# Normalising two chunks ahead in the first stage; a scan in PSUM, other program orders and fixed PSUM banks in the last

### Which function is being tuned?

```
xn = layernorm(x)
x  = x + attention16heads_rope(xn) + sigmoid(xr @ W_r) * (relu(xk @ W_k)**2 @ W_v)
         # xr, xk: mixtures of xn and xn shifted by one token
xn = layernorm(x)
q, k, v = xn @ Wq + bq, xn @ Wk + bk, xn @ Wv + bv           # 8 heads of 64
a  = softmax over heads of (sum_d q*k * scale)
state[t] = decay * state[t-1] + (1 - decay) * a[t] * v[t]    # over 2048 tokens
o  = (q * state + sigmoid(q * aug)) @ Wo + bo
x  = x + layernorm(o) + tanh(xn @ weight @ aux1 @ aux2 + bias)
```

### What does the change do?

First stage: VectorE normalises chunk c + 2 in step c, and mixes chunk c + 1 ahead of the gate of chunk c; TensorE transposes chunk c + 1 behind the values; ScalarE evacuates that behind the values, and GpSimd takes the difference ahead of its last rotation.

Last stage: every kind of item has its own PSUM bank. The scan, the product with q and the addition to the gate work on the bank that holds the transposed weights, on VectorE, two channel groups at a time; the last column of the state is copied out. The two normalisations of a step share one reciprocal root, and ScalarE applies it. The order of TensorE, ScalarE and GpSimd changes: the output projection of chunk c - 1 comes at the end of step c, the gate and the next attention's high part come early.

```diff
-        state = [sb(f"state{p}", [P, IT, CH]) for p in range(2)]
+        state = sb("state", [P, IT])
...
         def step1(c, more):
-            return ([("qk", c, j) for j in range(4)] + [("v", c, 0), ("v", c, 1), ("fk", c, 0), ("fk", c, 1),
-                    ("r", c, 0), ("r", c, 1)] + [("t", c + 1, 0), ("t", c + 1, 1)] * more
-                    + [("fv", c, 0), ("fv", c, 1)])
+            return ([("qk", c, j) for j in range(4)] + [("v", c, 0), ("v", c, 1)]
+                    + [("t", c + 1, 0), ("t", c + 1, 1)] * more
+                    + [("fk", c, 0), ("fk", c, 1), ("r", c, 0), ("r", c, 1), ("fv", c, 0), ("fv", c, 1)])
...
+        def step3(c, before, more):
+            return ([("q", c, j) for j in range(IT)] + [("op", c + 1, 0), ("op", c + 1, 1)] * more
+                    + [("k", c, j) for j in range(IT)] + [("v", c, 0), ("lg", c, 0), ("v", c, 1), ("lt", c, 0)]
+                    + [("v", c, 2), ("f", c, 0), ("f", c, 1), ("v", c, 3)] + [("t", c + 1, 0), ("t", c + 1, 1)] * more
+                    + [("aw", c, j) for j in range(IT)] + [("wo", c - 1, 0), ("wo", c - 1, 1)] * before)
+        bank3 = {"q": (0, 1, 2, 4), "op": (1, 0), "k": (2, 4, 3, 1), "lg": (4,), "lt": (6,), "v": (5, 0, 5, 0),
+                 "f": (1, 2), "t": (3, 2), "aw": (6, 1, 3, 5), "wo": (4, 2)}
...
 # TensorE, first stage
                     by_token(banks, ("v", c, pair), pair, xn_t[p], w_v, DT, 1)
+                if there(segment, c + 1):
+                    xn_transposes(banks, turn, c + 1)
                 pe.wait_ge(mix_ready, turn * NC + (c + 1))
...
-                if there(segment, c + 1):
-                    xn_transposes(banks, turn, c + 1)
                 pe.wait_ge(kact_ready, turn * NC + (c + 1))
...
 # ScalarE, last stage
+            def normalise2(dst, src, i):
+                for t in range(TT):
+                    last = nc.scalar.activation(dst[:, t, :], src[:, t, :], ACT.Identity,
+                                                bias=nt2[:, 1, i, t:t + 1], scale=nt2[:, 0, i, t:t + 1])
+                return last
...
                 if c >= 1:
                     output_hi(turn, c - 1)
+                if there(segment, c + 2):
+                    attention_hi(turn, c + 2)
+                for j in range(IT):
+                    last = nc.scalar.activation(gate2[:, j, :], q2[p][:, j, :], ACT.Tanh, scale=half_aug[:, j:j + 1])
+                last.then_inc(gate2_ready, 1)
...
+                keep_values(0)
+                if c >= 2:
+                    output_normal(turn, c - 2)
                 act.wait_ge(lgs_ready, turn * NC + (c + 1))
                 nc.scalar.activation(aw[:, :, :], aw[:, :, :], ACT.Exp).then_inc(ex_ready, 1)
+                if there(segment, c + 1):
+                    residual_normal(turn, c + 1)
...
 # VectorE, first stage
+                if there(segment, c + 2):
+                    norm(turn, c + 2)
                 if there(segment, c + 1):
-                    norm(turn, c + 1)
+                    mix(turn, c + 1)
...
-                if there(segment, c + 1):
-                    mix(turn, c + 1)
...
 # VectorE, last stage
+            def scan_heads(banks, turn, c, j0):
+                done = turn * (IT * NC) + (IT * c + j0)
+                pair = range(j0, j0 + 2)
+                dve.wait_ge(v2_ready, turn * (2 * NC) + (2 * c + j0 // 2 + 1))
+                for j in pair:
+                    held = banks.arrived(("aw", c, j))
+                    v.tensor_tensor(held, v2[:, j, :], held, ALU.mult).then_inc(vaw_ready, 1)
+                for i, j in enumerate(pair):
+                    held = banks.arrived(("aw", c, j))
+                    dve.wait_ge(vaw_ready, done + (i + 1))
+                    start = 0.0 if c % NC == 0 else state[:, j:j + 1]
+                    v.tensor_tensor_scan(held, decay[:, j:j + 1].to_broadcast([P, CH]), held, start,
+                                         ALU.mult, ALU.add).then_inc(state_ready, 1)
+                for i, j in enumerate(pair):
+                    held = banks.arrived(("aw", c, j))
+                    dve.wait_ge(state_ready, done + (i + 1))
+                    v.tensor_copy(state[:, j:j + 1], held[:, CH - 1:CH]).then_inc(state_kept, 1)
+                for i, j in enumerate(pair):
+                    held = banks.arrived(("aw", c, j))
+                    dve.wait_ge(state_kept, done + (i + 1))
+                    v.tensor_tensor(held, held, q2[c % 2][:, j, :], ALU.mult).then_inc(qs_ready, 1)
+                for i, j in enumerate(pair):
+                    held = banks.arrived(("aw", c, j))
+                    dve.wait_ge(qs_ready, done + (i + 1))
+                    v.scalar_tensor_tensor(o2[:, j, :], held, 1.0, gate2[:, j, :],
+                                           ALU.add, ALU.add).then_inc(banks.free(("aw", c, j)), 1)
...
-                if c >= 2:
-                    output_norm()
-                if there(segment, c + 1):
-                    residual_norm(banks, turn, c + 1)
+                roots([0] * there(segment, c + 1) + [1] * (c >= 2))
...
+                scan_heads(banks, turn, c, 0)
+                if c >= 1:
+                    take_output(banks, turn, c - 1)
+                scan_heads(banks, turn, c, 2)
+                dve.drain().then_inc(o2_full, 1)
...
 # GpSimd, last stage
-                for j in range(IT):
-                    pool.wait_ge(state_ready, turn * (IT * NC) + (IT * c + j + 1))
-                    last = g_.tensor_tensor(o2[:, j, :], q2[c % 2][:, j, :], state[c % 2][:, j, :], ALU.mult)
-                last.then_inc(qs_ready, 1)
```

More of the change, by code:

```diff
@@ L136, in build @@
         aw_wide = sb("aw_wide", [P, TT, INNER])
-        aw_small = sb("aw_small", [P, 3, TT])
+        aw_small = sb("aw_small", [P, TT])
         z2 = sb("z2", [P, TT, D])
         f2 = [sb(f"f2{p}", [P, TT, D]) for p in range(2)]
-        stats2 = sb("stats2", [P, TT, 6])
-        mv2 = sb("mv2", [P, TT, 2])
-        nt2 = sb("nt2", [P, TT])
+        stats2 = [sb(f"stats2{i}", [P, TT, 6]) for i in range(2)]
+        mv2 = sb("mv2", [P, 2, TT, 2])
+        nt2 = sb("nt2", [P, 2, 2, TT])
         second.close()
@@ L225, in build, with __init__, lay @@
         class Ring:
[L226 to L234, removed]
+            def __init__(self, used, bank, head, loop, tail, turns):
+                used = list(used)
+                def lay(items):
+                    place = {}
+                    for x in items:
+                        n = bank(x, sum(used))
+                        place[x] = (n, used[n])
+                        used[n] += 1
+                    return place
+                self.place = {"head": lay(head)}
+                before = list(used)
+                self.place["loop"] = lay(loop)
+                self.rounds = [n - m for n, m in zip(used, before)]
+                used = [m + turns * n for n, m in zip(self.rounds, before)]
+                self.place["tail"] = lay(tail)
+                self.used = used
@@ L243, in build @@
         SEG1 = {"head": [], "loop": [0, 1, 2, 3], "tail": [0, 1, 2, 3]}
-        ring1 = Ring(0, [("t", 0, 0), ("t", 0, 1)], sum((step1(c, True) for c in SEG1["loop"]), []),
+        ring1 = Ring([0] * NRING, lambda x, k: k % NRING, [("t", 0, 0), ("t", 0, 1)], sum((step1(c, True) for c in SEG1["loop"]), []),
                      sum((step1(c, c < 3) for c in SEG1["tail"]), []), TURNS)
[L247 to L252, removed]
+        def step3(c, before, more):
[3 more added lines that the diff above has]
+                    + [("aw", c, j) for j in range(IT)] + [("wo", c - 1, 0), ("wo", c - 1, 1)] * before)
@@ L263, in __init__ @@
                 self.eng, self.place = eng, ring.place[segment]
-                self.past = turn * ring.rounds if segment == "loop" else 0
+                self.past = [turn * n if segment == "loop" else 0 for n in ring.rounds]
             def claim(self, item):
-                k = self.place[item]
-                self.eng.wait_ge(free[k % NRING], self.past + (k // NRING + OPEN))
-                return psum[:, k % NRING, :]
+                bank, n = self.place[item]
+                self.eng.wait_ge(free[bank], self.past[bank] + (n + OPEN))
+                return psum[:, bank, :]
             def arrived(self, item):
-                k = self.place[item]
-                self.eng.wait_ge(full[k % NRING], self.past + (k // NRING + 1))
-                return psum[:, k % NRING, :]
+                bank, n = self.place[item]
+                self.eng.wait_ge(full[bank], self.past[bank] + (n + 1))
+                return psum[:, bank, :]
             def was_read(self, item):
-                k = self.place[item]
-                self.eng.wait_ge(free[k % NRING], self.past + (k // NRING + 1 + OPEN))
-                return psum[:, k % NRING, :]
+                bank, n = self.place[item]
+                self.eng.wait_ge(free[bank], self.past[bank] + (n + 1 + OPEN))
+                return psum[:, bank, :]
```

(86 more changed lines are left out.)

73 lines of the change are left out of this document (32 added, 41 removed).

### What does the profiler show before the change?

The page is one execution under the profiler, slowest core; times in us unless marked ns, Lnnn a source line. Parts: engine busy times, 40 slices in busy tenths (PEclk is TensorE's granted clock), DMA queues, the critical chain, the costliest instruction groups (busy, mean ns, idle before and its releaser), DMA issues.

```text
span 3712.1 us, 81569 instructions
## 1 busy us (share of the span) xinstructions
PE 3455.9 (93%) x29136; PEld 1809.0 (49%) x29136; DVE 3324.5 (90%) x6345; ACT 2565.9 (69%) x4746; POOL 784.7 (21%) x448
## 2 busy tenths in 40 slices
PE   7988699999999999999999999999999968888885
PEld 4555344444444444444444444444444437777774
DVE  6777599999999999999999999999999827888886
ACT  2223158888888888888888888888888834334332
POOL 6778410000000000000000000000000015666665
PEclk9999779999999999999999999999999979999997
DMA  4443501121111211112111112111121021111110
GB/s 148 123 133 117 116 24 23 28 36 23 23 24 23 40 24 23 24 23 35 28 23 23 23 27 36 23 23 24 23 40 23 6 71 40 52 47 62 53 35 23
DMA packets 91915, 159.12 MB, mean 43 GB/s; under 512 B 18568, under 2 KB 54664, under 8 KB 85120
## 3 DMA queue, kind: packets, MB, share of 16 engines
q1 hardware_dynamic: 91520, 153.86, 19.2%
HBM read 93.01 MB, written 60.82 MB: 41 GB/s over the span
## 4 chain that ended last, share of the span: by engine, by line
PE 70%; POOL 12%; issue 9%; POOLq 4%; DVE 2%; DMA 1%; DVEq 1%; ACT 1%; SPq 0%; ACTq 0%
PE psum L653 30%; PE psum L631 20%; PE psum L640 18%; POOL o L1338 2%; POOLq L1246 2%; POOL r_cos L1247 2%; PE psum L568 1%; POOL o_lo L1308 1%; POOL x_in L1255 1%; POOL r_sin L1245 1%; POOLq L1322 1%; POOLq L1320 1%; POOL a_raw L1298 1%; DVE o L1213 1%; POOL xc L1313 1%
## 5 line engine op out<-in xcount | busy, mean ns | idle before, releaser
L1060 DVE TENSOR_REDUCE max_part<-psum 128x1 f32<-128x512 f32 x4096 | 2469.2, 677 | 54.5 <-PE psum L631 54.3
L853 ACT ACTIVATE probs<-psum 128x512 f32<-128x512 f32 x4096 | 2155.0, 598 | 324.5 <-PE psum L640 319.4
L631 PE MATMUL psum<-k_stk,q_stk 48*128 48x512 f32 x4096 | 1494.1, 456 | 44.1 <-DMA k_stk<-scratch_k 32.1
L640 PE MATMUL psum<-q_stk,k_stk 50*128 50x512 f32 x4096 | 1460.0, 451 | 0.0
L653 PE MATMUL psum<-probs,v_head 128*32 128x340 f32 (+3 forms) x16384 | 1209.9, 390 | 0.1
L631 PEld LDWEIGHTS psum<-k_stk,q_stk 48*128 48x128 f32 x4096 | 659.4, 187 | 578.1 <-issue 426.7
L640 PEld LDWEIGHTS psum<-q_stk,k_stk 50*128 50x128 f32 x4096 | 650.9, 185 | 433.7 <-ACT probs L853 382.9
L653 PEld LDWEIGHTS psum<-probs,v_head 128*32 128x32 f32 x16384 | 377.1, 109 | 464.0 <-issue 442.1
L1283 POOL COPY v_head<-v_all 128x512 f32 (+1 forms) x32 | 19.6, 614 | 2342.6 <-ACT o_head L781 2342.6
L781 ACT ACTIVATE parts<-r_cos 128x512 fp32r<-128x512 f32 x64 | 40.2, 630 | 270.1 <-POOL r_cos L1247 269.8
L549 PE MATMUL psum<-xn_t,w_qk 128*128 128x512 f32 x256 | 116.4, 608 | 24.7 <-ACTq L797 20.0
(11 more groups left out here) (145 smaller groups left out, 3481.1 us busy)
## 6 DMA issues: line engine op xcount, KB each, us to landing
q_stk<-scratch_q SPq DMA_DIRECT2D x192, 128.0 KB, 5.9
k_stk<-scratch_k SPq DMA_DIRECT2D x192, 128.0 KB, 7.3
scratch_q<-parts SPq DMA_DIRECT2D x32, 512.0 KB, 3.6
scratch_k<-parts SPq DMA_DIRECT2D x32, 512.0 KB, 4.1
scratch_o<-o_head SPq DMA_DIRECT2D x256, 34.0 KB
x_in<-in_x SPq DMA_DIRECT2D x16, 512.0 KB, 3.9
scratch_x<-x_in SPq DMA_DIRECT2D x16, 512.0 KB, 2.9
a_raw<-scratch_o SPq DMA_DIRECT2D x32, 256.0 KB
```

Source lines behind the costliest of these rows:

```text
L631: mm(psum[:, NST + n % NMX, :], q_stk[buffer(u)][rows, q0:q0 + P].bitcast(F32R), k_stk[buffer(u)][rows, k0:k0 + 512].bitcast(F32R), start= ...
L640: mm(psum[:, n % NST, :], k_stk[buffer(j)][rows, kt * P:(kt + 1) * P].bitcast(F32R), q_stk[buffer(j)][rows, q0:q0 + 512].bitcast(F32R), st ...
L853: nc.scalar.activation(probs[kt % NP][:, c * 512:(c + 1) * 512], psum[:, n % NST, :], ACT.Exp, scale=HD ** -0.5).then_inc(st_free[n % NST], 1)
L1060: v.tensor_reduce(max_part[g_off % 3][:, row, chunk:chunk + 1], psum[:, NST + n % NMX, :], AX.X, ALU.max)\
```

### How fast was the old version?

| what | us |
|---|---|
| time before, median of 3 runs (3708.32 to 3710.77) | 3710.35 |
| profiled execution, its own time | 3713.89 |
| profiled execution, span in the trace | 3712.1 |
| TensorE matmul busy (93%) | 3455.9 |
| VectorE busy (90%) | 3324.5 |
| ScalarE busy (69%) | 2565.9 |
| GpSimd busy (21%) | 784.7 |
| first stage: two starts of the GpSimd addition to x_in (L1255), one chunk apart | 246.03, 271.20 |
| last stage: two starts of the GpSimd difference o_lo (L1308), one chunk apart | 3328.06, 3367.66 |
| last stage: one small VectorE operation of the reciprocal root (L974) | 0.170 |

### What did the forecast say?

The prediction took a GpSimd and VectorE loop to bound the first stage and a nearly all-VectorE loop the last; 3710 - 27 - 50 = 3633 us, stated as 3636 us, range 3592 to 3684.

### What happened to the run time?

| kernel | us, median | runs | lowest to highest |
|---|---|---|---|
| before | 3709.34 | 4 | 3708.17 to 3710.77 |
| changed | 3624.33 | 4 | 3616.27 to 3627.18 |

What follows compares the result with a forecast made beforehand.

Steps and rivals of the forecast that it cites:

- The forecast gain of 74 us: Whole kernel: from 3710 us to 3636 us, with a chance of 0.87 for faster.
- the VectorE loop: Last stage: scan in two halves, residual, query-key product, roots, softmax, transposes, nearly all VectorE, about 36.5 us a chunk.
- VectorE's net saving: Last stage: VectorE's work a chunk falls by about 3 us net, from 33.4 to 30.5 us.
- the 1.77 us of its row: Last stage's scan: time taken from its profile row; the slower case had scans in PSUM no faster than this.
- the copies: Last stage: small copies that VectorE gains, some 1.2 us a chunk.
- The waits: Last stage: with its waits the VectorE loop takes about 36.5 us a chunk, over 30.5 us of VectorE work.
- 50 us were forecast for the last stage: Last stage: gain of about 3.1 us a chunk over 16 chunks, 50 us in all.
- TensorE's floor: Last stage: TensorE is busy 34.5 us of a 39.60 us chunk; the new loop stays above that.
- moving the normalisations to ScalarE: Last stage: VectorE loses eight normalisations of 0.48 us, 3.8 us a chunk.
- The first stage: First stage: two TensorE waits vanish, a chunk falls from 25.17 to about 23.4 us, 27 us in all.
- The forecast's other side: Last stage: serial VectorE loop grows to 41.5 us a chunk, eating the first stage's gain: 3720 us; slower had chance 0.09.

### Why was the prediction right on the direction and too small in the last stage?

The main cause of the measured 85 us: in the last stage the scan, the product and the addition to the gate run on VectorE with their data in PSUM, so the serial loop that ends each chunk no longer waits for GpSimd's product nor collides with GpSimd over SBUF (operations of the two that take longer side by side than alone); the new orders and banks let that shorter loop run. The stretch from the first widening of the weights to the end went from 642.6 to 566.3 us, 76 of the 88 us that the span lost. With the new orders and banks kept, but the block in SBUF and the product on GpSimd again, the kernel took 3694.8 us against 3624.3: about 70 of the 85 us were gone. With the block in SBUF but the product on VectorE it took 3681.9 us; with one 2.4 us addition of GpSimd then moved out of its way, still in SBUF, 3630.7.

The forecast gain of 74 us came near the measured 85 partly by luck: it had some 13 us too much for the first stage and some 26 too little for the last.

- That the VectorE loop ends the last stage's chunk, and not TensorE, was right. With 32 of TensorE's 206 matmuls a chunk left out the time stayed at 3623.6 us; with some 2 to 4 us a chunk added by collisions on VectorE it grew by 57 us. That the loop is nearly all VectorE was too strong: in the chain of waits of a regular chunk of 33.5 us some 7 us run over ScalarE and 2.7 over TensorE.
- The term that was mis-sized is VectorE's net saving, forecast as 3 us a chunk: it measured 6 (33.7 to 27.2 or 27.9 us). The scan was priced at the 1.77 us of its row, as if that were its own time. It was a mean of scans that ran alone (1.25 us) and scans that stood against GpSimd's product (median 2.13). In the changed kernel it takes 1.27 us, 2.0 us a chunk less, a saving that the forecast put at nothing; the copies it had at 1.2 us took 0.6. The waits were sized well: forecast 6 us a chunk on top of VectorE's work, measured 6.3 in a chunk of 33.5 us. The mean chunk went from 39.2 to 34.3 us, 4.9 us where 3.1 were forecast: 50 us were forecast for the last stage, and 76 measured from the first widening on.
- That TensorE's floor is 34.5 us was wrong: the same 206 records of matmuls a chunk now take 32.7 us. Part of it is clock: two chunks of the kernel before at a granted clock of 0.96 had 34.6 and 34.7 us of TensorE, the one ahead of them at 1.00 had 33.45. This view is two windows of the last of these chunks: TensorE stands still for 2.5 us, waiting for GpSimd's a_lo, then the granted clock is 0.64 for a while (starts of the same matmul 0.21 us apart instead of 0.117, so at the lower level, 1.2 GHz, for part of it). In the changed kernel's regular chunk the wait is gone and the clock is 1.00.

```profile
3321.40:3323.90 2.50, 0.02 (x1) 0.00 (x0) 2.28 (x1) 0.00 (x0) 2.49 (x2) 1.00 0.00 0
...
3326.00:3330.00 4.00, 3.46 (x20) 2.32 (x20) 3.81 (x9) 1.98 (x2) 1.94 (x1) 0.64 0.02 6
```

- That moving the normalisations to ScalarE saves the loop 3.8 us a chunk was wrong. Put back on VectorE they added 3.0 us to its work, but only 0.6 to 1.1 us to a regular chunk and some 6 us in all, where the intervals overlap. The chain of waits shows why: ScalarE's eight stand in the same loop.
- The first stage was forecast at a gain of 27 us and gave 13.9 by the start of attention (13.5 in the run with that stage put back). A chunk went from 25.2 to 23.8 us where 23.4 was forecast: the mixing moved beside GpSimd's rotations and its median went from 739 to 1750 ns. And about 7 us were given back at the start (15 chunks of 1.37 us make 20.5): VectorE now normalises the second chunk ahead of the first rotation, which begins at 30.8 us instead of 24.1.
- The forecast's other side, a loop that grows to 41.5 us because banks are held, didn't come in the changed kernel. (By the forecast's own terms that would have been 3713 us, 3710 - 27 + 30, and not the 3720 it gave.) Something like it came with the scan block alone in the old order, where the banks are taken in turn: 3737.9 us, and 3718.6 with an early gate, TensorE waiting 4 to 5 us a chunk for held banks. The block needs the new orders and banks, and they need the block, or one in SBUF that doesn't collide: with them but with the scan in SBUF and the product on GpSimd the kernel took 3694.8. Which of the new orders and banks it takes was not tried.

The Trainium skill, page "SBUF — State Buffer", section "Who interferes with whom", says that a VectorE instruction with two inputs in SBUF contends with a GpSimd instruction that reads SBUF, that one with at most one, outside VectorE's 2-port performance modes, doesn't, and that the loser waits for the whole instruction of the other. The traces agree: the scan with its data in PSUM and only the decay from SBUF stayed between 1260 and 1286 ns, also beside a 2.4 us addition of GpSimd; with both in SBUF it went from 1252 up to 3354 ns, 2.1 us more, against GpSimd operations of 2.4 us.

### What carries over to other kernels?

The mean duration of a group is not the price of its instruction: where minimum, median and maximum lie far apart, look at what the other engine does in the long ones, and price the instruction by the minimum. On a serial VectorE loop, either keep one operand of each instruction in PSUM or move GpSimd's work on SBUF to stretches where VectorE doesn't read two SBUF operands; here the second, one moved line, was worth nearly as much as the first (51 of 57 us). A block that holds PSUM banks longer should come with an order in which no engine wants those banks early: here it gained nothing in the old one. And when a product moves to another engine, look at what its neighbours then read: the operation behind it can become the one that collides.

### What did the runs show of the hardware that was not expected?

At the return of the hardware loop VectorE stands still for about 3 us with nothing that the profile shows to wait for, and in the changed kernel the chunk there takes 38.6 us instead of 33.5. This is its chain of waits there (start, us, what). The kernel before shows no longer chunk at the return (39.45, 39.57 and 39.62 us in a row). What the 3 us are, and whether they are what makes the chunk longer, was not tried; the trace has two such chunks, 5 us longer each, some 10 us in all.

```profile
3245.43 0.45 issue
3245.88 0.15 DVE o L1227
3246.10 1.06 DVEq L1284
3247.16 0.13 issue
3247.43 2.98 issue
3250.75 1.15 DVEq L1153
```
